# Folded bias rows in TensorE, earlier columns, a direct first high half, two low halves on VectorE, and new instruction lists

## The edit

It has six parts.

- The row `bo` is added inside the fold product, by a third product over one partition, and VectorE only copies the result out. The first load of rows is then two rows into one partition, not a broadcast to 128.
- The columns and the adjacency matrix of stream 0 are asked for before x of streams 1 and 2, and the q weights ahead of the k weights.
- For stream 0, `T_hi` comes straight out of PSUM with gain and shift, ahead of `T_full`.
- The low halves of the k and q weights of L0 are taken by VectorE.
- From 7 us of the replay on, the number of fillers in a gap is rounded up at 260 ns each, where it was rounded down at 430 ns.
- The durations in the replay and the lists of all engines are new.

```diff
-    return "w_lo" if isinstance(JOBS[j][1], tuple) else "w_lo_pool"
+    return "w_lo" if isinstance(JOBS[j][1], tuple) else "w_lo_dve" if JOBS[j][0] in EARLY else "w_lo_pool"
...
+            if start[op] > WARMED and since:
+                count = -(-max(start[op] - max(free, since[n]), 0) // FILLER_WARM)
...
+                    if s == 0:
+                        sp.dma_start(own_rows[0:1, :, :], src.unsqueeze(0)).then_inc(rows_in[0].sem, 16)
...
+                    last = mm(flat(op, D), ident[0:1, 0:1].broadcast_to([1, P]), own_rows[0:1, 1 if l else 0, :], start=False, stop=True)
...
+                    if (s, l) in DIRECT:
+                        read(u)
+                        act.wait_ge(cols_in.sem, 16)
+                        for c in range(C):
+                            last = activation(xT[s][:, 0, c], halves(u)[:, c], ACT.Identity, bias=cols[SHIFT[l]][:, c:c + 1], scale=cols[GAIN[l]][:, c:c + 1])
+                        last.then_inc(hi_taken.sem, 1)
...
+                elif name == "w_lo_dve":
+                    high = chunk(w[JOBS[s][0]][:, 0], s, l).bitcast(F32)
+                    dve.wait_ge(*w_hi_ready.at(("w_hi", s, l, 0)))
+                    V.tensor_tensor(chunk(w[JOBS[s][0]][:, 1], s, l), staged(s, l), high, ALU.subtract).then_inc(w_lo_ready[name].sem, 1)
...
-                    taken_by(("fold", 0, l, 0), V.tensor_tensor(row, flat(("fold", 0, l, 0), D), row, ALU.add))
+                    taken_by(("fold", 0, l, 0), V.tensor_copy(row, flat(("fold", 0, l, 0), D)))
```

More of the change, by code:

```diff
@@ L68 @@
 SHIFT = {"0": "ln1_b", "0m": "ln2_b"}
+EARLY = ("k0", "q0")
+DIRECT = {(0, "0")}
 FOLDED = {"o0": 0, "o3": 3}
@@ L74 @@
            ("bq3", "L2_gnn_bq", C), ("bk3", "L2_gnn_bk", C), ("bv3", "L2_gnn_bv", C))
-ROWS = (("bo0", "L0_gnn_bo"), ("b2", "L0_gnn_b2"), ("bo3", "L2_gnn_bo"), ("bo4", "L3_gnn_bo"),
+ROWS = (("bo0", "L0_gnn_bo"), ("bo3", "L2_gnn_bo"), ("b2", "L0_gnn_b2"), ("bo4", "L3_gnn_bo"),
         ("g1", "L1_gnn_ln_g0"), ("b_1", "L1_gnn_ln_b0"), ("g2", "L1_gnn_ln_g1"), ("b_2", "L1_gnn_ln_b1"),
@@ L82 @@
            "store": (500, 2150)},
-    "PE": {"T": (436, 601), "k": (956, 1121), "q": (956, 1121), "v": (956, 1121), "S": (1050, 1200), "fold": (860, 1030), "P": (436, 601), "O": (298, 463),
+    "PE": {"T": (436, 601), "k": (956, 1121), "q": (956, 1121), "v": (956, 1121), "S": (1050, 1200), "fold": (1290, 1460), "P": (436, 601), "O": (298, 463),
            "o": (956, 1121), "h": (956, 1121), "y": (956, 1121), "qk": (956, 1121), "S1": (444, 609), "P1": (218, 383),
@@ L89 @@
     "DVE": {"square": (370, 450), "floor": (220, 310), "bias": (370, 450), "edges": (220, 310), "stats": (1080, 1110), "T_lo": (600, 680), "v_rest": (602, 680), "mask": (980, 1110), "P_lo": (598, 677), "O_out": (534, 612), "o_add": (790, 870),
-            "y_add": (609, 692), "mask1": (457, 595), "p_inv": (90, 150), "rescale": (400, 480), "apply": (420, 500), "fold_add": (340, 420), "centre": (400, 480), "w_lo": (600, 682)},
+            "y_add": (609, 692), "mask1": (457, 595), "p_inv": (90, 150), "rescale": (400, 480), "apply": (650, 730), "fold_out": (400, 480), "centre": (400, 480), "w_lo": (600, 682), "w_lo_dve": (600, 690)},
     "POOL": {"consts": (850, 980), "rstd": (720, 720), "affine": (2580, 2680), "add_row": (1240, 1300),
@@ L101 @@
            ("o_add", 0): (600, 680), ("o_add", 3): (600, 680), ("S1", 4): (888, 1053)}
-STEP_APART = {("load", 0): (500, 1900), ("stats", "0"): (600, 630), ("rstd", "0"): (680, 680), ("apply", "0"): (210, 290),
+STEP_APART = {("load", 0): (500, 1900), ("stats", "0"): (600, 630), ("rstd", "0"): (680, 680), ("apply", "0"): (325, 405),
               ("A", 4): (432, 597), ("o_add", 4): (395, 475), ("stats", 4): (600, 630), ("rstd", 4): (680, 680), ("store", 4): (500, 2050)}
-MOVED = {"load": 1350, "load_adj": 600, "load_cols": 200, "load_rows": 6500, "w_load": 900}
-MOVED_FIRST = {("load", 0): 1500, ("load_rows", 0): 1100, **{("w_load", JOB[name]): 1350 for name in ("k0", "q0", "v0", "o0", "w1")}}
+MOVED = {"load": 900, "load_adj": 450, "load_cols": 200, "load_rows": 6000, "w_load": 900}
+MOVED_FIRST = {("load", 0): 1000, ("load", 1): 1400, ("load", 2): 1400, ("load_rows", 0): 100, ("w_load", JOB["k0"]): 1500, ("w_load", JOB["q0"]): 1500, ("w_load", JOB["w1"]): 1300}
 START, COLD = 730, 12500
 HOP = {"SP": 100, "PE": 50, "ACT": 40, "DVE": 40, "POOL": 85}
-SHARED = {"apply": "DVE", "square": "DVE", "floor": "DVE", "bias": "DVE", "edges": "DVE", "rescale": "DVE", "centre": "DVE", "affine": "POOL", "add_row": "POOL", "v_low": "POOL",
+SHARED = {"w_lo_dve": "DVE", "apply": "DVE", "square": "DVE", "floor": "DVE", "bias": "DVE", "edges": "DVE", "rescale": "DVE", "centre": "DVE", "affine": "POOL", "add_row": "POOL", "v_low": "POOL",
           "norm": "POOL", "h_lo": "POOL", "w_lo_pool": "POOL", "T_rest": "POOL"}
@@ L118 @@
 FILLER = 430
+WARMED, FILLER_WARM = 7000, 260
 QUEUED = 60
@@ L122 @@
     "SP":
[4 rows of a table removed]
[4 rows of a table added]
     "PE":
[19 rows of a table removed]
-    "ACT":
[20 rows of a table removed]
-    "DVE":
[24 rows of a table removed]
-    "POOL":
[10 rows of a table removed]
[19 rows of a table added]
+    "ACT":
[20 rows of a table added]
+    "DVE":
[24 rows of a table added]
+    "POOL":
[10 rows of a table added]
 }
 TAKER = {"T": "T_lo", "k": "k_out", "q": "q_out", "v": "v_rest", "S": "exp", "P": "P_lo", "O": "O_out", "o": "o_add", "h": "gelu",
-         "qk": "qk_out", "S1": "exp1", "P1": "P1_out", "u": "u_out", "A": "o_add", "y": "y_add", "fold": "fold_add"}
+         "qk": "qk_out", "S1": "exp1", "P1": "P1_out", "u": "u_out", "A": "o_add", "y": "y_add", "fold": "fold_out"}
 def graphs(s, l):
@@ L269, in graph @@
             l = FOLDED[name]
-            op("fold_add", 0, l, 0, op("fold", 0, l, 0, *loads, ("load_cols", 0, 0, 0)), ("load_rows", 1 if l else 0, 0, 0))
+            op("fold_out", 0, l, 0, op("fold", 0, l, 0, *loads, consts, ("load_cols", 0, 0, 0), ("load_rows", 0, 0, 0)))
     def halved(name, s, l, i, high, low, *deps):
@@ L278, in split @@
         if l in FULL:
+            if (s, l) in DIRECT:
+                hi = op("T_hi", s, l, 0, t, ("load_cols", 0, 0, 0))
+                return hi, op("T_rest", s, l, 0, op("T_full", s, l, 0, hi))
             full = op("T_full", s, l, 0, t, ("load_cols", 0, 0, 0) if l in SHIFT else None)
@@ L341, in graph @@
         nx = normalised(s, "0", *load)
-        row = op("add_row", s, "0", 0, *nx, ("fold_add", 0, 0, 0))
+        row = op("add_row", s, "0", 0, *nx, ("fold_out", 0, 0, 0))
         o = attention(s, 0, split(s, "0", *nx, consts))
@@ L345, in graph @@
         nx = normalised(s, "mid", op("o_add", s, 0, 0, o, row))
-        row = op("add_row", s, "mid", 0, *nx)
+        row = op("add_row", s, "mid", 0, *nx, ("load_rows", 1, 0, 0))
         t = split(s, "0m", *nx)
@@ L356, in graph @@
         t = split(s, 3, *x)
-        row = op("add_row", s, 3, 0, ("T", s, 3, 0), ("fold_add", 0, 3, 0))
+        row = op("add_row", s, 3, 0, ("T", s, 3, 0), ("fold_out", 0, 3, 0))
         o = attention(s, 3, t)
@@ L373, in step @@
         return 0, 0, 0
+    if name == "T_hi" and (s, l) in DIRECT:
+        return 905, 1000, 0
     at = "0" if name == "load" else l
     if (at, s) in APART and (name, l) in STEP_APART:
-        return (*STEP_APART[name, l], 750 if name == "load" else 0)
+        return (*STEP_APART[name, l], 500 if name == "load" else 0)
     return (*STEP_IN.get((name, l), STEP[name]), moved)
@@ L551, in build @@
             at += n
+        own_rows = sb("own_rows", [P, FIRST_ROWS, D], F32)
         rows_all = sb("rows_all", [P, len(ROWS), D], F32)
@@ L656, in build @@
         w_hi_ready = signal("w_hi_ready", "w_hi")
-        w_lo_ready = {"w_lo": signal("w_lo_ready", "w_lo", only=lambda op: not isinstance(JOBS[op[1]][1], tuple)), "w_lo_pool": signal("w_lo_pool_ready", "w_lo_pool")}
+        w_lo_ready = {"w_lo": signal("w_lo_ready", "w_lo", only=lambda op: not isinstance(JOBS[op[1]][1], tuple)), "w_lo_pool": signal("w_lo_pool_ready", "w_lo_pool"),
+                      "w_lo_dve": signal("w_lo_dve_ready", "w_lo_dve")}
         rest_ready = signal("rest_ready", "T_rest")
@@ L727, in _ @@
                 elif name == "load_rows":
-                    part = slice(0, FIRST_ROWS) if s == 0 else slice(FIRST_ROWS, len(ROWS))
-                    src = t["rows"][part, :]
-                    sp.dma_start(rows_all[:, part, :], src.unsqueeze(0).broadcast_to([P, src.shape[0], D])).then_inc(rows_in[s].sem, 16)
+                    src = t["rows"][0:FIRST_ROWS, :] if s == 0 else t["rows"][FIRST_ROWS:len(ROWS), :]
+                    if s == 0:
+                        sp.dma_start(own_rows[0:1, :, :], src.unsqueeze(0)).then_inc(rows_in[0].sem, 16)
+                    else:
+                        sp.dma_start(rows_all[:, FIRST_ROWS:len(ROWS), :], src.unsqueeze(0).broadcast_to([P, src.shape[0], D])).then_inc(rows_in[1].sem, 16)
                 elif name == "w_load":
@@ L787, in _ @@
```

(18 more changed lines are left out.)

## The program it belongs to

```python
x = _L0_gnn_ref(x, adj, adj, ...)  # layer norm, 8 heads, output product, layer norm, MLP 256-1024-256
x = _L1_gnn_ref(x, adj, ...)       # twice: one head of 128, context product, layer norm
x = _L2_gnn_ref(x, adj, ...)       # 8 heads, output product, layer norm
x = _L3_gnn_ref(x, adj, ...)       # one head of 256, output product, layer norm
# in L0, where the change acts:
nx = _ln(x, ln1_g, ln1_b)
q, k, v = nx @ wq + bq, nx @ wk + bk, nx @ wv + bv   # split into heads
attn = softmax(q @ k.T / sqrt(HD) + bias)
x1 = x + (attn @ v) @ wo + bo
```

## Where the time went without the edit

| what | value |
|---|---|
| time, median of 3 runs | 238.72 us (238.04 to 239.21) |
| the profiled execution's own time | 240.16 us |
| its span, slowest core | 236.6 us |
| mean granted TensorE clock of that core | 0.971 |
| PE, DVE, ACT, POOL busy on the page | 93%, 77%, 73%, 54% |

### Its profile

The page is one execution under the profiler, slowest core; times in us unless marked ns, Lnnn a source line. Parts: engine busy times, 40 slices in busy tenths (PEclk is TensorE's granted clock), DMA queues, the critical chain, the costliest instruction groups (busy, mean ns, idle before and its releaser), DMA issues.

```text
span 236.5 us, 5849 instructions; the slowest of 8 cores (232.7 to 236.6 us)
## 1 busy us (share of the span) xinstructions
PE 218.9 (93%) x2024; PEld 206.2 (87%) x2024; DVE 182.7 (77%) x698; ACT 171.8 (73%) x437; POOL 127.3 (54%) x125
## 2 busy tenths in 40 slices
PE   7797699999999999999999999999999999999770
PEld 7697598899999999998999999998989979988560
DVE  2684999989696334774961489999999999979994
ACT  2594799999997989485669457965987998263420
POOL 3736549496696854824636611233832846768212
PEclk9998999999998999999999889999999999999796
DMA  6743040843003110020300200000020000000007
GB/s 144 213 104 121 3 136 1 235 123 85 11 0 104 32 46 3 0 49 0 91 0 0 84 8 3 3 0 3 0 49 0 3 1 3 1 3 0 0 0 177
DMA packets 10827, 10.86 MB, mean 46 GB/s; under 512 B 816, under 2 KB 10544, under 8 KB 10672
## 3 DMA queue, kind: packets, MB, share of 16 engines
q1 hardware_dynamic: 10800, 10.50, 16.9%
HBM read 9.45 MB, written 1.05 MB: 44 GB/s over the span
## 4 chain that ended last, share of the span: by engine, by line
PE 58%; DVE 25%; DMA 6%; issue 4%; ACT 2%; POOL 1%; SPq 1%; DVEq 0%
PE bank L826 28%; PE bank L972 9%; DVE bank L1147 5%; PE bank L913 4%; PE bank L938 4%; PE bank L1002 4%; DMA rows_all<-in_rows 3%; DVE stats L1182 3%; DMA stage<-in_L_gnn_wq 3%; PE bank L932 2%; PE bank L951 2%; DVE p L1143 2%; PE bank L988 2%; DVE x L1251 2%; DVE xn L1209 2%
## 5 line engine op out<-in xcount | busy, mean ns | idle before, releaser
L1147 DVE CUSTOM_DVE_ANT_0 bank<-bank,bias 128x128 f32<-128x128 f32 x152 | 39.0, 322 | 12.5 <-PE bank L988 10.6
L771 POOL TENSOR_TENSOR rstd<-var_eps,minus_half 128x2 f32<-128x2 f32 (+1 forms) x26 | 17.8, 684 | 44.5 <-DVE var_eps L1189 43.9
L1079 ACT ACTIVATE e<-bank,neg_max 128x128 f32<-128x128 f32 x128 | 37.1, 417 | 5.1 <-DVE neg_max L1147 5.1
L826 PE MATMUL bank<-xT,w_w 128*128 128x256 f32 x240 | 36.2, 294 | 0.6 <-DVE xT L1143 0.2
L826 PEld LDWEIGHTS bank<-xT,w_w 128*128 128x128 f32 x240 | 31.4, 194 | 1.6 <-DVE xT L1143 1.0
L826 PE MATMUL bank<-w_o,xT 128*128 128x256 f32 x192 | 29.7, 291 | 0.0
L1143 DVE TENSOR_TENSOR p<-bank,p 128x512 f16<-128x512 f32 x32 | 21.5, 682 | 9.7 <-ACT p L1084 9.7
L972 PE MATMUL bank<-w_w,hT 128*128 128x256 f32 x192 | 28.4, 289 | 0.0
L806 POOL TENSOR_TENSOR hT<-h,hT 128x512 fp32r<-128x512 f32 x16 | 20.6, 1291 | 12.2 <-ACT hT L1100 12.2
L826 PE MATMUL bank<-xT,w_k 128*128 128x256 f32 x144 | 24.2, 289 | 2.1 <-DVE rows_all L1205 1.4
L826 PE MATMUL bank<-xT,w_q 128*128 128x256 f32 x144 | 25.9, 298 | 0.2 <-ACT xT L1044 0.2
(11 more groups left out here) (93 smaller groups left out, 536.1 us busy)
## 6 DMA issues: line engine op xcount, KB each, us to landing
stage<-in_L_gnn_w SPq DMA_DIRECT2D x8, 256.0 KB, 3.8
rows_all<-in_rows SPq DMA_DIRECT2D x1, 1280.0 KB, 11.3
x<-in_x SPq DMA_DIRECT2D x3, 256.0 KB, 6.3
out<-x SPq DMA_DIRECT2D x3, 256.0 KB, 4.1
adj<-in_adj SPq DMA_DIRECT2D x4, 128.0 KB, 7.1
stage<-in_L_gnn_WcT SPq DMA_DIRECT2D x2, 256.0 KB, 2.7
stage<-in_L_gnn_Wo SPq DMA_DIRECT2D x2, 256.0 KB, 3.1
x<-in_x SPq DMA_DIRECT2D x2, 128.0 KB, 2.7
```

The costliest lines, as they stand in the source:

```text
L771: nc.gpsimd.tensor_tensor(rstd[s][:, g], var_eps[s][:, g], minus_half[:, g], ALU.pow).then_inc(rstd_ready.sem, 1)
L826: last = mm(dst, *pair, start=n == m == c == 0, stop=n == len(PAIRS) - 1 and c == C - 1, skip_group_check=True)
L1079: last = activation(e[:, item(s, l, i) % E_RING, g, :], by_block(u)[:, g], ACT.Exp, scale=-1.0, bias=neg_max[turn(s, l)][:, b, n:n + 1])
L1147: return V.tensor_tensor_reduce(out=scores, in0=scores, in1=mask, op0=ALU.add, op1=ALU.min, scale=-scale, scalar=least, accum_out=neg)
```

## On the chip

The edit saved 3.9% of the run time.

The kernel after takes 229.62 us (median of 4 runs, 229.43 to 230.39) against 238.87 us before (238.04 to 239.21). The ratio of the runs is 0.9614, with a 95% interval of 0.9584 to 0.9644: 3.9% faster, or 9.25 us by the medians.

What follows compares the result with a forecast made beforehand. The prediction took TensorE to bound the kernel once it runs, with ScalarE as full, leaving the gain to the opening. Its sum was 2 + 1 + 1.5 - 0.5 = 4 us, giving 234.7 us, range 231.5 to 238.5.

Steps and rivals of the forecast that it cites:

- full middle: From 30 us on TensorE is busy 29.49 of 30 us, so a later stage has little idle time to close.
- An earlier high half: Opening: columns asked for earlier and high half first start the first k product near 7.7, not 9.70: about 2 us.
- a transpose moved back: Opening: stream 1's transpose at 12.49, held 1.37 us by VectorE, goes behind stream 0's products: about 1 us.
- a better clock: Opening, 12.5 to 15 us: fuller gaps avoid part of TensorE's granted clock of 0.50: about 1.5 us.
- 0.5 us taken off: At 30 to 60 us ScalarE and TensorE are full; an earlier start is kept only if loads and lists keep pace.
- the first scores: Opening: they would start near 15.5 us in place of 19.99 us, 4.5 us sooner.
- the one on the end: End, TensorE busy 12.22 of 22 us: a chain of VectorE and TensorE in turn, left as it is, no gain counted.
- The rival named: New lists hold TensorE in the middle, fillers delay products near the end: opening's gain lost, 2 us more, 240.7 us; slower 0.10.

## Review

### Why the prediction was right in direction and wrong in size

The prediction was 234.7 us with a range of 231.5 to 238.5; the kernel after took 229.62 us, faster than the whole range. It summed 4 us of gain, all of it in the opening, and the change made 9.25 us against 238.87 us.

**The main cause of the outcome** is a new order of work at both ends of the kernel, not in its full middle. The new opening alone, with the old order from 30 us on, took 234.58 us (ratio 0.9799, 4.8 us). The new order from 30 us on alone took 235.67 us (0.9844, 3.7 us). The kernel after with only the order from 180 us on put back took 234.38 us. At the 16th of the 64 exponentials of the first layer the gain stood at 5.3 us, at the 48th at 4.7 us. The other piece came in the last layers, from the end of the one-head layers on, where the kernel before took 68.0 us to the end of the span and the kernel after 64.8 us (medians over the cores).

**The opening was sized about right, in part by luck.** An earlier high half, a transpose moved back and a better clock, with 0.5 us taken off, were to give 4 us; this stands against 4.8 us with the new opening alone. But the first scores were to come 4.5 us sooner, and on the median core they came 2.4 us sooner. The other 2.9 us by the 16th exponential were made between them and 30 us, which the prediction did not look at: TensorE was busy 6.3 to 9.0 of 10 us from 20 to 30 us before, and 9.8 us after. Its terms:

- The first product was forecast 2 us sooner. The median core moved from 9.3 to 8.1 us, 1.2 us. The first scores were forecast at 15.5 us and came at a median of 14.0 us; the median of before was 16.5 us, since the 19.99 us that the forecast started from was the worst core.
- The wait of 1.37 us of stream 1's transpose was put down to its place in the list. It was there on two cores of eight (at most 0.42 us on the others), and VectorE, applying the norm beside GpSimd's low halves, took 2.75 us there for a pair that takes 0.74 us alone. In the kernel after no core shows this.
- Half clock was taken for one stretch at 12.5 to 15 us, to be avoided in part by fuller gaps, for 1.5 us. The clock did stay at 1.00 on all cores, but not through fillers: with the old filler rule the kernel after took 230.28 us (0.9622), and the new rule alone in the kernel before gave 238.96 us (0.9958). The order of loads and lists did it. The old opening with the new later order had half clock before 30 us on 7 of 8 cores, the new opening with the old later order on none, and the kernel after without its data path changes on none.
- The direct high half, the two low halves and the folded row were worth 2.3 us by the ratios (0.6 to 4 us): without all three the kernel took 231.73 us (0.9710). Only 0.3 us of that stood at the 48th exponential.

**That the full middle has little to gain by itself was right.** From the 48th exponential of the first layer to the end of the one-head layers the kernel after took 111.3 or 111.4 us on its cores, and the kernel before 111.4 to 111.6 us on its four cores that kept the full clock there.

**The step that failed** is the one on the end, which the prediction called a chain of VectorE and TensorE in turn and left as it was. It was given nothing in the sum, and it was worth 3.7 us: the new order from 30 us on alone gave that (0.9844), and the middle has no part in it. With the order from 180 us on put back the kernel lost 4.4 us by the ratios (234.38 us; 0.9799 less 0.9614, of 239 us), about 1 us of it for changing lists on the way. TensorE was busy 12.22 of 22 us there at a mean clock of 0.84, and both numbers asked what order the chain ran in. In the kernel before, two instructions of VectorE that take the mean off (centrings) ran beside GpSimd's addition of a row and took 1.90 us, where they take 0.91 us alone. The masking of another stream's scores stood behind them, TensorE idled 1.43 us, and on five of eight cores the clock fell from 2.4 to 1.2 GHz just behind it. The new list puts the centrings ahead of the addition. That one move, made alone in the kernel before, took it to 237.08 us (0.9914, 2.1 us), and its profiled execution had no core at half clock near the end; undone alone in the kernel after, it gave 231.56 us (0.9674). So this move is over half of the 3.7 us: 0.8 us for the wait, and the clock for the rest.

This agrees with what the Trainium skill says in "SBUF — State Buffer", section "SBUF: two separate sides": a VectorE instruction with two operands in SBUF and a GpSimd instruction that reads SBUF exclude each other, and the later one waits out the whole instruction. The centring reads x and a row, both from SBUF, and the second of the two took 1.50 us in place of 0.47 us, to 0.3 us past the end of GpSimd's addition. The output addition reads one operand from PSUM, and ran 0.87 us for its pair beside GpSimd's additions.

**The rival named**, that lists made for other durations would stall the middle and lose 2 us, did not happen: TensorE was busy 29.60 of 30 us from 30 to 60 us, against 29.49 before.

What stays open is which of the other moves in the last layers make the rest of that part, about 1.4 us, the stores among them. From the start of the last copy to the end it takes 7.6 us after and 8.5 us before, and the first store is issued at a median of 216.7 us after, against 224.7 us with the old order from 180 us on. How the opening's order shares its gain between loads and products was not tried apart either.

### What to carry to other kernels

A stage in which TensorE is busy only about half of the time (here 12.22 of 22 us) can win from a new order as much as the opening did, also when the change seems to be about another stage; read its chain before leaving it out of the sum. Where one engine can hold up the instructions of another, the place of such an instruction in its list counts twice: its own delay (1.90 for 0.91 us), and the delay of whatever stands behind it. When a forecast starts from the slowest core, look at the other cores first: here the worst core had 6.8 us at half clock in its opening, and half of the cores had none. And when lists are cut to find where a gain is made, compare the lengths of stages too: each seam here cost about 1 us of its own.

### What the runs showed of the hardware

VectorE's instructions took far longer beside GpSimd's than alone at three places: applying the norm (1.35 to 1.5 us for 0.41 us) in the opening before, rescaling (1.89 us a pair for 0.88 us) near 149 us with three parts taken back, and centring (1.90 or 2.36 us a pair for 0.91 us) at the end.

Half clock came behind a wait of TensorE of 1.43 us, with shorter ones around it: in the kernel after with the old order from 180 us on, TensorE was busy 3.22 of 5 us from 215 to 220 us on core 2, and the clock of that stretch was 0.75. It struck five of eight cores. Core 3 waited as long and was also busy 3.22 of 5 us, and its clock stayed at 1.00, so something differs from core to core that no run here shows. In the profiled executions with waits of 0.86 us (one old place in the kernel after) or 0.56 us (one new place in the kernel before), it struck none.

The kernel before also showed a clock between the two levels in its profiled execution. Cores 4 to 7, one die (half of the chip), ran at 0.81 in three stretches each, of 2.3 to 13.1 us, that began within 2 us of each other, while no core of the other die did. The same stretch of core 5 and of core 0:

```profile
127.00:140.00 13.00, 13.00 (x117) 12.49 (x116) 6.41 (x23) 8.03 (x22) 5.90 (x6) 0.81 0.13 42
```

```profile
127.00:140.00 13.00, 13.00 (x129) 12.50 (x128) 8.37 (x37) 8.41 (x24) 4.83 (x5) 1.00 0.14 42
```

Both are busy all 13 us, and core 5 runs 117 instructions where core 0 runs 129. The Trainium skill tells in "TensorE: Matmul & The Clock Gate", section "Seeing it yourself", of a limiter that takes a whole die to 13/16 of the clock, which is 0.8125, when three of its cores run dense products, and that holds while the load lasts. The level and the die agree with the trace. That it holds while the load lasts does not: core 5 was back at 1.00 from 140 to 160 us, busy 20 of 20 us, and the kernel after, its cores busy over 29 of 30 us from 30 to 60 us, shows no such stretch on any core.
